# A graph layer with expert banks on one core: three-pass mix, targets behind the divisions, spread zero rows, shorter table, ring of six blocks

**Profile.** How to read it: one execution, slowest core, us unless ns; L and a number is a source line. 1 busy time by engine, 2 the same in 40 slices (tenths; PEclk the granted TensorE clock), 3 DMA queues, 4 the chain that set the end, 5 groups by cost and what they waited for, 6 DMA issues and landing times. The chain is left out here.

```text
span 3067.9 us, 38994 instructions
## 1 busy us (share of the span) xinstructions
PE 2381.9 (78%) x10157; PEld 1667.9 (54%) x10158; DVE 2098.0 (68%) x4369; ACT 1058.1 (34%) x1942; POOL 1487.5 (48%) x1249
## 2 busy tenths in 40 slices
PE   4598998989399996788888787887874577756675
PEld 2366766666166664445445454454542466646564
DVE  4788888886289886676767777676773655535554
ACT  1356666665122222122312222122220444424333
POOL 1167777777256665443543535445352254522222
PEclk8699999999699998789989898898986688868878
DMA  9944545449599994223233332433323588865654
GB/s 369 363 108 93 106 92 107 92 103 300 103 221 235 234 231 133 67 75 101 81 107 95 92 97 79 109 92 96 98 62 93 127 170 169 168 165 207 237 203 158
DMA packets 270019, 447.59 MB, mean 146 GB/s; under 512 B 106441, under 2 KB 106569, under 8 KB 263686
## 3 DMA queue, kind: packets, MB, share of 16 engines
q1 hardware_dynamic: 145800, 297.49, 34.4%
q0 software_dynamic: 124160, 149.40, 21.1%
HBM read 240.24 MB, written 210.82 MB: 147 GB/s over the span
## 5 line engine op out<-in xcount | busy, mean ns | idle before, releaser
L1617 PE MATMUL bank<-room_kvp,qz 128*125 128x512 f32 x640 | 338.4, 684 | 15.3 <-DVE qz L1828 15.3
L2179 DVE TENSOR_TENSOR phi_q_lo<-bank,phi_q_hi 128x512 fp32r<-128x512 f32 x192 | 127.8, 687 | 219.8 <-ACT phi_q_hi L2152 218.3
L1617 PEld LDWEIGHTS bank<-room_kvp,qz 128*125 128x125 f32 x640 | 137.6, 219 | 190.8 <-issue 157.9
L2084 POOL DMA_INDIRECT fq_rows<-ysum,where x96 | 149.8, 1561 | 184.9 <-DVE ysum L2213 168.8
L1499 POOL TENSOR_TENSOR rows<-rows,scale 125x512 f32<-125x512 f32 x80 | 103.9, 1299 | 243.8 <-DMA rows<-u_dram 243.8
L2087 POOL DMA_INDIRECT out<-ysum,where x96 | 94.2, 981 | 255.6 <-DVE ysum L2215 241.0
L1518 POOL DMA_INDIRECT fq_rows<-rows,slot_i x80 | 94.4, 1180 | 247.0 <-DVE rows L1857 224.8
L634 POOL DMA_INDIRECT agg<-sums,dst_now x80 | 166.5, 2081 | 64.7 <-issue 24.9
L1712 ACT ACTIVATE stdz<-mvz 125x4 f32<-125x4 f32 x20 | 4.1, 205 | 550.1 <-DVE mvz L1843 550.1
L1833 DVE TENSOR_TENSOR rows<-bank,rows 125x512 f32<-125x512 f32 x80 | 55.3, 692 | 185.9 <-PE bank L1617 185.9
L641 POOL TENSOR_TENSOR ph_lo<-ph,ph_hi 125x512 fp32r<-125x512 f32 x80 | 117.9, 1474 | 127.9 <-ACT ph_hi L728 127.7
(11 more groups left out here) (430 smaller groups left out, 7632.2 us busy)
## 6 DMA issues: line engine op xcount, KB each, us to landing
agg<-zeros SPq DMA_DIRECT2D x32, 1300.0 KB, 16.5
mean<-agg SPq DMA_DIRECT2D x20, 910.0 KB
xn<-in_x SPq DMA_DIRECT2D x20, 896.0 KB
u<-in_x SPq DMA_DIRECT2D x20, 896.0 KB
u_dram<-u SPq DMA_DIRECT2D x20, 896.0 KB
rows<-u_dram SPq DMA_DIRECT2D x20, 896.0 KB
room_proj<-fq_rows SPq DMA_DIRECT2D x12, 1028.0 KB, 6.0
room_kvp<-fq_rows SPq DMA_DIRECT2D x12, 1028.0 KB, 6.3
```

Source lines behind the costliest of these rows:

```text
L1617: m = pe.matmul(bank[6 - j % 2][0:R, :], qz[:, f, j * R:j * R + R], kvp[:, f, :], start=(f == 0), stop=(f == KC - 1))
L2084: pool.indirect_dma_start(out=fq_halves, in_=ysum[par][:, n, :], in_offset=None, compute_op=ALU.add, out_offset=to).then_inc(s_add[par], 16)
L2179: dve.tensor_tensor(lo[:, at, :], bank[h][:, :].rearrange("p (c n) -> p c n", c=2), hi[:, at, :].bitcast(F32), ALU.subtract).then_inc(s_lo, 1)
```

**Old kernel.**

| what | value |
| --- | --- |
| time, median of 3 runs | 3068.58 us (3063.49 to 3068.84) |
| profiled execution: its time, its span | 3069.64 us, 3067.9 us |
| busy: PE, DVE, ACT, POOL | 2381.9, 2098.0, 1058.1, 1487.5 us |
| mix products (L1617), first and last start | 1276.4 to 2322.2 us |
| 1262 to 2330 us: PE busy | 456.56 of 538 us, then 439.11 of 530 us |
| TensorE's wait for den_lo (L1608), page | 121.6 us |
| 690 to 845 us: DMA share | 0.82 |
| 2760 to 3030 us: TensorE's waits for room_v, room_proj | 46.2 us, 45.8 us |

**Reference program.**

```python
xn = layernorm(x)
...                                   # gnn(xn): gathers and adds over 10,000 edges, batchnorm
q_phi, k_phi = phi(q), phi(k)         # elu + 1 of projected heads, 8 heads of 64
kv = einsum('bnhf,bnhd->bhfd', k_phi, v)
z = 1.0 / einsum('bnhf,bhf->bnh', q_phi, k_phi.sum(axis=1))
mix = einsum('bnhf,bhfd,bnh->bnhd', q_phi, kv, z).reshape(N, 512) @ w_proj + b_proj
x = x + gnn + mix
x2 = layernorm(x)
for bank in (sp, fq):                 # top-1 routing, 8 experts, capacity 5120
    expert = argmax(softmax(x2 @ Wr + br)); pos = rank of the row within its expert
    y += (gelu(x2 @ W1[expert] + b1) @ W2[expert] + b2) * gate * (pos < CAP)
y += gelu(x2 @ Ws1 + bs1) @ Ws2 + bs2
out = x + y
```

**Modification.** The mix product is taken as three fp32r passes of high and low halves; ScalarE makes the high halves of the divided queries, GpSimd the low ones, and `x2_hi` and `x2_lo` are reused for them. The target arithmetic (`slots`) is split: the ranks stay where they were, the rest goes behind the divisions. The normalisation of the next group goes from VectorE to ScalarE. The zero rows that `sp_rows` and `fq_rows` need are written in steps 5 to 14 of the first pass, not behind its loop. The block table takes fewer instructions, GpSimd makes half of the low halves of `W2`, and the second half of `W2` is waited for by itself. The banks use six rooms. Some semaphores are merged (`s_past`, `s_gh`, `s_norm2`), which nothing else depends on.

```diff
+RING = 6
...
-                    groups(sp, load)
-                    ends = [m * N + far for m in range(EXPERTS // 2) for far in (0, N - BLOCK)]
-                    for at in ends:
...
-                    for at in ends + [BANK_ROWS, BANK_ROWS + BLOCK]:
...
+                    starts = [m * N + far for m in range(EXPERTS // 2) for far in (0, N - BLOCK)] + [BANK_ROWS, BANK_ROWS + BLOCK]
+                    for s in range(NG):
+                        load(s, s % 2, s // 2)
+                        if 5 <= s < 5 + len(starts):
...
+            qz_hi, qz_lo = x2_hi, x2_lo
+            kvp_hi = sb(st, "kvp_hi", [P, KC, D], F32R)
+            kvp_lo = sb(st, "kvp_lo", [P, KC, D], F32R)
...
+                    def low_qz(i):
+                        for f in range(KC):
+                            pool.wait_ge(s_zh, i * KC + f + 1)
+                            pool.tensor_tensor(qz_lo[:, f, :], qz[:, f, :], qz_hi[:, f, :].bitcast(F32), ALU.subtract).then_inc(s_zl, 1)
...
                     def step(i, par, half, front, back):
                         if front:
                             base(i, par, half)
+                            low_qz(i)
                         if back:
                             scatter_sp(i - 1, 1 - par)
...
                         if f == 1 and back:
-                            pe.wait_ge(s_slot, i)
+                            pe.wait_ge(s_pl, i)
...
                     def mix(i, j):
-                        if j == 0:
-                            pe.wait_ge(s_qz, (i + 1) * KC)
                         if j >= 2:
                             pe.wait_ge(s_xp, i * C + j - 1)
+                        if j == 0:
+                            pe.wait_ge(s_qz, i * KC + 3)
+                        at = slice(j * R, j * R + R)
                         for f in range(KC):
-                            m = pe.matmul(bank[6 - j % 2][0:R, :], qz[:, f, j * R:j * R + R], kvp[:, f, :],
-                                          start=(f == 0), stop=(f == KC - 1))
+                            if j == 0:
+                                pe.wait_ge(s_zl, i * KC + f + 1)
+                            m = split_product(pe, bank[6 - j % 2][0:R, :], (qz_hi[:, f, at], qz_lo[:, f, at]),
+                                              (kvp_hi[:, f, :], kvp_lo[:, f, :]), f == 0, f == KC - 1)
...
+                    def high_qz(i, back):
+                        if back:
+                            act.wait_ge(s_h, i)
+                        for f in range(KC):
+                            act.wait_ge(s_qz, i * KC + f + 1)
+                            act.activation(qz_hi[:, f, :], qz[:, f, :], ACT.Copy).then_inc(s_zh, 1)
+
+                    def normalise_x(i, par):
+                        act.wait_ge(s_now, i)
+                        act.wait_ge(s_nt, i * KC)
+                        for c in range(C):
+                            k = act.activation(zn[0:R, c, :], x_in[par][0:R, c, :], ACT.Identity,
+                                               bias=now_shift[0:R, c:c + 1], scale=now_stat[0:R, 1, c:c + 1])
+                        k.then_inc(s_n, 1)
...
                         if front:
                             inverse_den(i)
                         if back:
-                            slots(ch, i - 1, 1 - par)
+                            ranks(ch, i - 1)
                         if front:
                             low_den(i)
                             for f in range(KC):
                                 divide(i, f)
+                        if back:
+                            slots(ch, i - 1, 1 - par)
...
+                        for e in range(EXPERTS, EB):
+                            pool.wait_ge(s_w2_hi, e + 1)
+                            low2 = w2_lo[0:FF + 1, e, :]
+                            pool.tensor_tensor(low2, low2.bitcast(F32), w2_hi[0:FF + 1, e, :].bitcast(F32), ALU.subtract)
...
-                        act.wait_ge(s_w2, 64)
                         for e in range(EB):
+                            if e % EXPERTS == 0:
+                                act.wait_ge(s_w2[e // EXPERTS], 32)
...
+            blocks_in = rooms + [sb(st, f"room_{k}", [P, 2 * PAIR]) for k in range(4, RING)]
...
-                                wait(sp, s_ysum, twice + 2 * (k - 3) if not isinstance(k, int) or k >= 4 else 0)
+                                wait(sp, s_ysum, twice + 2 * (k - RING + 1) if not isinstance(k, int) or k >= RING else 0)
```

More of the change, by code:

```diff
@@ L837, in variances @@
                         ch.join()
-                        settle(dve, s_past_dve)
+                        settle(dve, s_past)
                         for n in range(k.start, k.stop):
@@ L1272, in gps_layer_kernel @@
             s_wh2 = sem("s_wh2")
[L1273 to L1275 removed]
+            s_norm2 = sem("s_norm2")
             s_ch = sem("s_ch4")
@@ L1287, in _ @@
                     pe.matmul(bank[0][:, :], ones[0:R, :], u_acc[0:R, :], start=True, stop=True)
-                    pe.matmul(bank[1][:, :], ones[0:R, :], q_acc[0:R, :], start=True, stop=True).then_inc(s_tot, 1)
+                    pe.matmul(bank[1][:, :], ones[0:R, :], q_acc[0:R, :], start=True, stop=True).then_inc(s_norm2, 1)
                 @block.scalar
@@ L1297, in _ @@
                                    w1_all[:, :, 1, :, :].rearrange("p e c f -> p e (c f)").bitcast(F32), ACT.Copy).then_inc(s_wh2, 1)
-                    act.wait_ge(s_v2, 1)
-                    act.activation(std[:, :], var[:, :], ACT.Sqrt).then_inc(s_r2, 1)
+                    act.wait_ge(s_norm2, 2)
+                    act.activation(std[:, :], var[:, :], ACT.Sqrt).then_inc(s_norm2, 1)
                 @block.gpsimd
@@ L1359, in gps_layer_kernel @@
             now_stat = sb(st, "z_stat", [P, 2, C])
+            now_shift = sb(st, "z_shift", [P, C])
             bn = sb(st, "bnz", [P, C, 6])
@@ L1408, in gps_layer_kernel @@
             s_qz = sem("s_qz")
+            s_zh = sem("s_zh")
+            s_zl = sem("s_zl")
+            s_pl = sem("s_pl")
+            s_now = sem("s_now")
             s_mix = sem("s_mix")
@@ L1462, in step @@
                             wait(sp, s_n, i)
-                            settle(sp, s_past_sp)
+                            settle(sp, s_past)
                             sp.wait_ge(s_base, (i + 1) * C)
@@ L1491, in _ @@
                     pool.memset(carried[:, :], 0.0).then_inc(s_set, 1)
+                    pool.wait_ge(s_set, 2)
                     def base(i, par, half):
@@ L1506, in scatter_sp @@
                         pool.wait_ge(s_slot, b + 1)
-                        settle(pool, s_past_pool)
+                        settle(pool, s_past)
                         for j in range(C):
@@ L1545, in turn_x2 @@
                         wait(pe, s_o, b * C)
-                        settle(pe, s_past_pe)
+                        settle(pe, s_past)
                         pe.wait_ge(s_xp, (b + 1) * C)
@@ L1661, in step @@
                                 outputs(i - 1, j + 2)
-                    pe.wait_ge(s_set, 1)
+                    pe.wait_ge(s_set, 3)
                     turn_x(0)
@@ L1697, in gelu @@
                         wait(act, s_gl, b)
-                        act.activation(shared[0:FF, :], bank[4][0:FF, 0:G], ACT.Gelu, bias=b1[0:FF, EB:EB + 1]).then_inc(s_ge, 1)
+                        act.activation(shared[0:FF, :], bank[4][0:FF, 0:G], ACT.Gelu, bias=b1[0:FF, EB:EB + 1]).then_inc(s_gh, 1)
                     def high_shared(b):
                         wait(act, s_out, b * C)
-                        act.wait_ge(s_ge, b + 1)
+                        act.wait_ge(s_gh, 2 * b + 1)
                         act.activation(sh_hi[0:FF + 1, :], shared[0:FF + 1, :], ACT.Copy).then_inc(s_gh, 1)
@@ L1721, in step @@
                             exp_q(i, 2)
+                            if more(i, 1):
+                                normalise_x(i + 1, 1 - par)
                         if back:
@@ L1731, in step @@
                             high_den(i)
+                            high_qz(i, back)
                             if more(i, 1):
@@ L1734, in step @@
                             root(i)
-                    act.wait_ge(s_set, 1)
+                    act.activation(kvp_hi[:, :, :].rearrange("p c d -> p (c d)"), kvp[:, :, :].rearrange("p c d -> p (c d)"),
+                                   ACT.Copy).then_inc(s_set, 1)
+                    act.wait_ge(s_set, 3)
                     copy_x(0)
@@ L1740, in _, with statistics @@
                 def _(dve):
-                    def normalise_x(ch, i, par, half):
+                    def statistics(ch, i, par, half):
                         dve.wait_ge(s_x[par], 32 * (half + 1))
+                        wait(dve, s_n, i - 1)
                         ch.link(dve.tensor_copy(now_stat[0:R, :, :], row_stat[0:R, i, :, :]))
[L1744 to L1748, removed]
+                        dve.scalar_tensor_tensor(now_shift[0:R, :], now_stat[0:R, 0, :], -1.0, now_stat[0:R, 1, :],
```

(62 more changed lines are left out.)

50 lines of the change are left out of this document (24 added, 26 removed).

**After the run.** The edit saved 5.6% of the run time.

The changed kernel takes 2896.51 us (median of 4 runs, 2886.30 to 2899.86) against 3066.03 us before (4 runs, 3063.24 to 3068.84); the ratio is 0.9441, with a 95% interval of 0.9414 to 0.9469. The profiled execution's span is 2891.8 us, 176.1 us less than before.

| stretch (start of the first and of the last named instruction) | before, us | after, us | difference |
| --- | --- | --- | --- |
| start to the first normalisation of `x2` | 1295.5 | 1292.3 | -3.2 |
| first to last normalisation of `x2` (19 mix steps) | 1032.2 | 965.1 | -67.1 |
| to the first transpose of the first bank | 76.7 | 74.6 | -2.1 |
| to the first scatter of the second bank | 334.5 | 302.9 | -31.6 |
| to the last scatter of the second bank | 318.6 | 246.5 | -72.1 |

The account below looks back on a forecast made before the run. The change was taken to act in two long stages, mix steps and expert banks: 100 + 80 + 45 + 18 = 243 us gives 2825 us, put at 2840 for contention losses, range 2755 to 2935.

Parts of the forecast that it names:

- All four terms of the forecast: Mix stage 100 us, second bank 80, first bank 45, shorter table and spread zero rows 18: sum 243 us.
- the 15 us that it held back for losses: Whole kernel: the terms gave 2825 us, and 2840 was put for losses to contention.
- The ring in the second bank: Second expert bank: six rooms start loads two blocks earlier, hiding most of 92 us of TensorE waits; about 80 us.
- The ring in the first bank: First expert bank: six rooms gain 45 us, with DMA already at 0.77 and matmuls at a clock of 0.79.
- The mix stage: Twenty mix and routing steps, about 52 us each: every step gains about 5 us, 100 us in all.
- The products' 3.1 us: Mix step on TensorE: sixteen three-pass products take 11.0 us where fp32 spends about 14.1, 3.1 us less.
- The shorter wait for the denominators' low half: Mix step: TensorE waits 5.87 us behind VectorE's target arithmetic; targets after the divisions remove some 5 us.
- GpSimd's four low halves: Mix step: the mix waits for them, about 1.3 us each, behind the residual base; first product ends near 1649.5, not 1652.5.
- The table and the zero rows: Shorter table gives about 8 us; zero rows spread over the first stage, not queued at its end, about 10 us.
- The feared slower case: GpSimd's low halves and moved targets stretch each mix step 4 us, ring gains at most 40: about 3110 us; slower 0.05.

**Why the gain came out at 170 us and not at 228.**

The change was forecast at 2840 us, in a range of 2755 to 2935, faster by 228; it is 2896.51, faster by 170 (a ratio of 0.9441, 0.9414 to 0.9469). The main cause of the gain is the ring of six: with four rooms put back alone the kernel took 2995.38 us, so the ring carries 99 us. The other large part is the mix stage: with the targets before the divisions and the fp32 product put back, the kernel took 2965.17 us, so the new place of the targets and the three passes together carry 69 us. That makes 168 of the 170. All four terms of the forecast came out below their size, so none made up for another; only the 15 us that it held back for losses took up a part.

**The ring in the second bank** was right in mechanism and nearly in size. TensorE waited 92 us for two rooms' loads in a stretch of 270 us; the forecast was 80 us, the trace shows 72.1 between the first and the last scatter. But the loop that ended next was not in the forecast: with a third buffer of block results this stretch fell by another 60.7 us.

**The ring in the first bank** was forecast at 45 us and gave 31.6, and the step that failed is the reason for the smaller figure: I took the DMA share of 0.77 for a ceiling. (Without the 28 us ahead of the bank that this reading took in, it is 0.81.) With a third buffer of block results in addition, the first bank ran at a share of 1.03 and 238 GB/s instead of 0.91 and 183, it fell by another 63.7 us, and the whole kernel took 2769.75 us. The ceiling was the round trip of the scatters: two buffers of results, 6.6 us of a scatter on its way in one turn of the loop, and VectorE waiting for it 153.5 us over both banks, against 8.9 before. I had not looked for what would end last once the loads did not. The Trainium skill, Perfetto Trace Analysis, section Identifying the Most-Contended Engine, says that the occupancy of DMA misleads with 16 engines and wants HBM utilization, the throughput against its peak, instead; this trace agrees that the share misleads, with 183 GB/s at 0.91 and 238 at 1.03.

**The mix stage** was forecast at 5 us a step, 100 in all, and gave 3.5 a step, 67.1 over 19 steps. Three terms made up the sum:

- The products' 3.1 us were right as busy time: TensorE is busy 42.3 us of a step in place of 45.5.
- The shorter wait for the denominators' low half was put at 5 us and is 3.9 (119.6 against 46.4 us over 19 waits each), mostly because that low half itself now takes 1.72 us in a step whose GpSimd is at work, and not the 0.67 us it took right behind the targets.
- The failing step was to charge GpSimd's four low halves to the start of the mix alone: the base ends at 1643.3 in the old timeline, the low halves follow, and the first product ends at 1649.5, 6.2 us behind the base, not at 1652.5. That distance held, with 6.7 us in the new step. The 1652.5 did not: the old first product ran from 1649.07 to 1655.80, at a granted clock of 0.50. But the first product no longer sets the step. GpSimd's own loop does: the base, the low halves, eight scatters, their landing and the next load, 50.2 us in the step looked at, with hardly a wait for another engine in it.

Averaged over 16 steps of each trace, the eight scatters, which had waited for the results behind the product, fell from 23.5 to 11.9 us. Against that, the way from the base's end to the first scatter grew from 1.5 to 6.3 us with the low halves in it, the landing grew from 6.8 to 9.7, and the base and the load grew by 0.4. That leaves the 3.5 us. TensorE's wait of 85.2 us over 18 steps, 4.7 us each, for the first low half is the other side of the same loop, and more than the three passes save.

The runs fit this. With the fp32 product put back alone, so that no low halves stand in the loop, the kernel took 2874.51 us, 22 less than with the three passes. With the targets in their old place, the divisions end behind the base, the low halves no longer queue behind it, and the three passes do gain 34 us (2965.17 to 2931.52). The two halves of the change work against each other: 91 us for the targets with the fp32 product, 35 with the three passes. With the low halves on VectorE the kernel took 2868.06 us, and a step 49.4 us, about that of the fp32 product (49.6): GpSimd's scatters then wait for the targets, 72.6 us over 17 steps. The loop itself is read from the traces; no run took it apart, for instance with a third buffer for the rows.

**The table and the zero rows** were forecast at 18 us; the two traces show 5.3 (3.2 before the mix stage and 2.1 behind it). That is within what the changed kernels differ by where their code is the same: the first normalisation of `x2` starts between 1286.2 and 1293.1 us (1295.5 before), and the stretch behind the mix stage takes 74.6 to 77.8 us (76.7 before). The table's masks did become shorter (5.3 to 3.1 us), but half of the low halves of `W2` on GpSimd undid it: from the first instruction of the table to the first load it is 29.0 us before and 29.5 after. The zero rows land sooner (a median of 13.4 us in place of 21.7), and the stage behind the first pass starts 5.9 us earlier, but only 2.5 us are left at the last transpose of the second pass, still ahead of the mix stage; where they go was not traced. At the start of the mix stage TensorE waits 33.3 us for the low half of `kvp` on GpSimd, where it waited 28.7 for GpSimd's setup. These two terms were read from the traces and not tested by runs of their own.

**The feared slower case** had the moved targets and GpSimd's low halves hold each other up. The slowing is there in part, as the 1.72 us above show, but the step gained 3.5 us and did not lose 4.

**What to carry to other kernels.**

When a change takes away the wait that ends last, look for the loop that ends next, with its own buffers, before sizing the gain: here it was the scatter's round trip through two buffers, in the same block as the load that was hidden. A busy share of DMA is no ceiling by itself; the bytes moved a second rose by 30% while the share went from 0.91 to 1.03. Before work is moved to an idle engine, ask what its idle time waits for: GpSimd was idle for 16 us of a step, but that was the landing of its own scatters and the load behind them, so 4.9 us of low halves ahead of the scatters made the loop longer and were no free work.

**What the runs showed of the hardware.**

Some small VectorE operations took about 1.2 us while GpSimd was adding or subtracting, and 0.17 us when it was idle. These are the same two instructions of the target arithmetic, in a step of the changed kernel, where GpSimd makes the low halves:

```profile
1627.90 1.18 DVE L1845 SCALAR_TENSOR_TENSOR slot_f<-picked,slot_f 125x8 f32<-125x8 f32 x1
...
1630.34 1.18 DVE L1848 TENSOR_SCALAR slot_i<-slot_f 125x8 int32<-125x8 f32 x1
```

and with the low halves on VectorE, where GpSimd was done with its adds:

```profile
1618.36 0.17 DVE L1844 SCALAR_TENSOR_TENSOR slot_f<-picked,slot_f 125x8 f32<-125x8 f32 x1
...
1618.76 0.17 DVE L1847 TENSOR_SCALAR slot_i<-slot_f 125x8 int32<-125x8 f32 x1
```

The low halves of `W2` show it at full size. These are groups of instructions by line (count, then busy us and mean ns of one, then idle before them); the kernel before, sixteen on VectorE:

```profile
L2019 DVE TENSOR_TENSOR w_lo<-w_lo,w_hi 65x512 fp32r<-65x512 f32 x16 | 9.7, 682 | 0.0
```

The kernel after, eight on each engine at the same time:

```profile
L2006 POOL TENSOR_TENSOR w_lo<-w_lo,w_hi 65x512 fp32r<-65x512 f32 x8 | 12.6, 1607 | 12.7 <-ACT w_hi L2013 12.7
L2067 DVE TENSOR_TENSOR w_lo<-w_lo,w_hi 65x512 fp32r<-65x512 f32 x8 | 12.4, 1610 | 0.0
```

Two engines with half of the work each took longer than one with all of it. The Trainium skill, SBUF — State Buffer, section SBUF: two separate sides, says that VectorE operations with two SBUF inputs or in a two-port mode share one port pair with GpSimd, which either of them holds for a whole instruction; the trace agrees, with 1.18 us for an operation of 0.17 us next to GpSimd's subtractions of 1.22 us. Operations with one input from a PSUM bank were not slowed: the divisions kept 0.67 to 0.68 us beside GpSimd's adds.

TensorE's granted clock followed its idle time in the banks: 0.82 and 0.83 before, 0.91 and 0.93 with six rooms, 0.95 and 1.00 with the third buffer, where it was busy 94 and 95% of the time. So taking away a wait paid twice there. In the mix step shown, behind the wait of 5.44 us for the low half, the clock was 0.50 from 1627.9 to 1632.8 us, which is its lower level of 1.2 GHz, and the passes of the first product came 0.43 us apart; from 1632.8 to 1640 us it was 0.98, and they came 0.23 us apart.
